# The start-up loads of a four-layer graph network: first matrix in thirds, adjacencies and vectors issued by ScalarE's queue

**Profiler page.** How to read it: one execution, slowest core, us unless ns; L and a number is a source line. 1 busy time by engine, 2 the same in 40 slices (tenths; PEclk the granted TensorE clock), 3 DMA queues, 4 the chain that set the end, 5 groups by cost and what they waited for, 6 DMA issues and landing times.

```text
span 394.6 us, 7052 instructions; the slowest of 8 cores (392.6 to 394.6 us)
## 1 busy us (share of the span) xinstructions
PE 372.7 (94%) x2208; PEld 297.9 (76%) x2208; DVE 276.1 (70%) x1084; ACT 235.8 (60%) x749; POOL 178.2 (45%) x251
## 2 busy tenths in 40 slices
PE   2899999999999999999999999999998799999985
PEld 1667858665778899898998998988896486767654
DVE  6839475769877887786676767777632956686794
ACT  3458886988743464546564434645456488578781
POOL 5230536386752556553563432666211145425452
PEclk9999999999999999999999999999999899999999
DMA  7931038021000033040050030030010000000011
GB/s 204 200 113 57 0 69 122 33 61 63 2 0 0 2 84 78 0 122 0 2 151 11 1 120 2 2 101 2 0 60 2 1 1 2 0 22 22 20 42 61
DMA packets 13076, 18.08 MB, mean 46 GB/s; under 512 B 880, under 2 KB 13040, under 8 KB 13040
## 3 DMA queue, kind: packets, MB, share of 16 engines
q1 hardware_dynamic: 12896, 17.44, 17.3%
q10 hardware_dynamic: 144, 0.20, 0.1%
HBM read 16.06 MB, written 1.57 MB: 45 GB/s over the span
## 4 chain that ended last, share of the span: by engine, by line
PE 82%; ACT 5%; DMA 5%; DVE 2%; issue 2%; POOL 1%; SPq 0%; POOLq 0%; DVEq 0%
PE bank L312 17%; PE bank L314 16%; PE bank L313 16%; PE bank L420 9%; DMA weights<-weight 5%; PE bank L564 5%; PE bank L445 4%; PE bank L579 4%; PE bank L577 4%; PE bank L459 3%; ACT kT L688 2%; PE bank L555 2%; ACT probs L697 2%; ACT probsT L706 1%; PE bank L372 1%
## 5 line engine op out<-in xcount | busy, mean ns | idle before, releaser
L312 PE MATMUL bank<-weights_high,odd_high 128*128 128x384 f32 x240 | 91.9, 383 | 0.0
L697 ACT ACTIVATE probs<-probs,neg_row_max 128x128 f32<-128x128 f32 x192 | 75.0, 397 | 12.3 <-DVE row_abs L1069 12.0
L313 PE MATMUL bank<-weights_low,odd_high 128*128 128x384 f32 x240 | 80.5, 335 | 0.0
L920 POOL TENSOR_TENSOR probs<-probs,inv_kept 128x512 f32<-128x512 f32 x44 | 45.6, 1063 | 77.2 <-DVE inv_kept L1077 77.2
L314 PE MATMUL bank<-weights_high,odd_high 128*128 128x384 f32 x216 | 72.6, 336 | 0.0
L420 PE MATMUL bank<-kT,qT 128*128 128x512 f32 x96 | 51.1, 625 | 3.3 <-DVE neg_row_max L1059 3.3
L312 PEld LDWEIGHTS bank<-weights_high,odd_high 128*128 128x128 f32 x240 | 45.2, 189 | 4.8 <-issue 1.8
L1059 DVE CUSTOM_DVE_ANT_0 probs<-adj,bank 128x128 f32<-128x128 f32 x192 | 43.2, 282 | 8.0 <-PE bank L420 7.8
L313 PEld LDWEIGHTS bank<-weights_low,odd_high 128*128 128x128 f32 x240 | 45.3, 189 | 3.0
L314 PEld LDWEIGHTS bank<-weights_high,odd_high 128*128 128x128 f32 x216 | 40.6, 188 | 0.0
L1180 DVE TENSOR_TENSOR qT<-bank,vectors 128x384 f32<-128x384 f32 x48 | 26.6, 555 | 17.7 <-PE bank L314 17.6
(11 more groups left out here) (109 smaller groups left out, 852.9 us busy)
## 6 DMA issues: line engine op xcount, KB each, us to landing
weights<-weight SPq DMA_DIRECT2D x17, 576.0 KB, 4.9
vectors<-vector SPq DMA_DIRECT2D x19, 192.0 KB, 7.3
x<-x_in SPq DMA_DIRECT2D x8, 192.0 KB, 6.9
y_out<-x SPq DMA_DIRECT2D x8, 192.0 KB, 1.9
adj<-adj_in SPq DMA_DIRECT2D x2, 256.0 KB, 10.1
consts<-consts_in ACTq DMA_DIRECT2D x1, 192.0 KB, 3.5
```

The lines of the kernel that those rows point to most:

```text
L312: pe.matmul(to, left_high, right_high, start=c == 0, stop=False)
L313: pe.matmul(to, left_high, right_low, start=False, stop=False)
L697: ins = act.activation(probs[:, a % 2, h], probs[:, a % 2, h], ACT.Exp, scale=-1.0, bias=neg_row_max[:, a % 2, h:h + 1], accum_out=row_sum ...
L920: pool.tensor_tensor(probs[:, a % 2, at], probs[:, a % 2, at], inv_kept[:, a % 2, at].unsqueeze(2).to_broadcast([128, PER_CHUNK, NODES]), ...
```

**Starting point.**

- median of 3 runs: 398.37 us (395.98 to 398.55)
- profiled execution: 396.39 us, span 394.6 us (core 7; cores 392.6 to 394.6)
- TensorE busy: 372.7 us, 94%
- VectorE, ScalarE, GpSimd busy: 276.1, 235.8, 178.2 us
- granted clock, means of the cores: 0.995 to 1.000
- DMA: 18.08 MB, mean 46 GB/s over the span
- chain that ended last: TensorE 82%, ScalarE 5%, DMA 5%, VectorE 2%

**Task.**

```python
h = jnp.maximum(_layernorm(x, axis=-1), 0.0)
x = x + _L0_gnn_ref(h, adj, adj, Wq, Wk, Wv, bv, Wo, bo)   # attention, biased by adj + adj
# convolution: softmax(h h^T / sqrt(d)) * adj, rows normalised, then
ctx = (attn * upper) @ (h @ Wl.T + bl) + diag * (h @ Ws.T + bs) + (attn * lower) @ (h @ Wr.T + br)
# a layer norm and relu behind it; the last layer is attention with bias adj
# attention:
q = (x @ Wq.T).reshape(b, n, 12, 32); k = ...; v = (x @ Wv.T + bv)...
scores = jnp.einsum('bqhd,bkhd->bhqk', q, k) * scale + bias
out = jnp.einsum('bhqk,bkhd->bqhd', softmax(scores), v).reshape(b, n, h) @ Wo.T + bo
```

**Patch.** Matrix 0 is loaded by three DMAs, one for each 128 of its rows, with a semaphore each; VectorE rounds and splits each third by itself, between the pieces of hT, and TensorE waits for the third that it needs. The loads of the adjacencies and of the first pass's vectors move from SyncE to ScalarE, which issues them behind the normalisation of the first four graphs (the second half of the adjacencies behind the vectors and the rounding of hT). On SyncE matrix 2 now stands ahead of graphs 4 to 7.

```diff
--- before.py
+++ after.py
@@ -137,6 +137,9 @@
         weight_loaded = [sem(f"weight_loaded{s}") for s in range(SLOTS)]
         weight_rounded = [sem(f"weight_rounded{s}") for s in range(SLOTS)]
         weight_split = [sem(f"weight_split{s}") for s in range(SLOTS)]
+
+        first_loaded = [sem(f"first_loaded{k}") for k in range(CHUNKS)]
+        first_rounded, first_split = sem("first_rounded"), sem("first_split")
         out_stored = sem("out_stored")
         bn_done, mv_done, var_done, pow_done, rstd_done, h_made = (
             sem(s) for s in ("bn_done", "mv_done", "var_done", "pow_done", "rstd_done", "h_made"))
@@ -233,7 +236,8 @@
             return i % SLOTS
 
         def uses_of_slot(i):
-            return i // SLOTS + 1
+
+            return i // SLOTS + (1 if slot(i) else 0)
 
         block = ctx.enter_context(nc.Block())
 
@@ -241,7 +245,9 @@
         def _(sp):
             def load_weight(i):
                 p = max(q for q in range(PASSES) if FIRST_MATRIX[q] <= i)
-                if i >= RAW:
+                if i == RAW:
+                    sp.wait_ge(first_split, CHUNKS)
+                elif i > RAW:
 
                     sp.wait_ge(weight_split[slot(i - RAW)], uses_of_slot(i - RAW))
                 sp.dma_start(weights[:, i % RAW],
@@ -255,22 +261,16 @@
             def load_x(b):
                 sp.dma_start(x[:, b], x_in[b]).then_inc(x_loaded[b], 16)
 
-            def load_adj(half):
-                at = slice(half * GROUP, half * GROUP + GROUP)
-                sp.dma_start(adj[:, at], adj_in[at].rearrange("b n d -> n b d")).then_inc(adj_loaded[half], 16)
-
             load_x(0)
             load_x(1)
             load_x(2)
             load_x(3)
-            load_weight(0)
+            for k in range(CHUNKS):
+                sp.dma_start(weights[:, 0, k], weights_in[0][0][k * 128:(k + 1) * 128]).then_inc(first_loaded[k], 16)
             load_weight(1)
+            load_weight(2)
             for b in range(GROUP, GRAPHS):
                 load_x(b)
-            load_adj(0)
-            load_vectors(0)
-            load_weight(2)
-            load_adj(1)
             load_weight(3)
             load_weight(4)
             load_weight(5)
@@ -376,9 +376,12 @@
             def project_chunk(n, w, m, to, made):
 
                 i = FIRST_MATRIX[pass_of_attention(GROUP * n)] + w
-                wait_weight(i)
+                if i > 0:
+                    wait_weight(i)
                 at = slice(m * 128, (m + 1) * 128)
                 for c in range(CHUNKS):
+                    if i == 0:
+                        pe.wait_ge(first_split, c + 1)
 
                     pe.wait_ge(hT_kept, CHUNKS * n + c + 1)
                     mm = product(to[:, :], weights_high[:, slot(i), c, at], weights_low[:, slot(i), c, at],
@@ -838,9 +841,15 @@
             act.dma_start(consts[:], consts_in).then_inc(consts_loaded, 16)
             for b in range(GROUP):
                 normalise(b, b)
-            round_hT(0, 0)
-            round_hT(0, 1)
-            round_hT(0, 2)
+            for half in range(2):
+                at = slice(half * GROUP, half * GROUP + GROUP)
+                act.dma_start(adj[:, at], adj_in[at].rearrange("b n d -> n b d")).then_inc(adj_loaded[half], 16)
+                if half == 0:
+                    round_hT(0, 0)
+                    round_hT(0, 1)
+                    round_hT(0, 2)
+                    for v, vec in enumerate(vectors_in[0]):
+                        act.dma_start(vector(0, v), vec.partition_broadcast(128)).then_inc(vectors_loaded[0], 16)
             round_weight(1)
             for m in range(CHUNKS):
                 keep_q(0, m)
@@ -1018,10 +1027,12 @@
                 if r is not None:
                     moments_of(r, r % GRAPHS)
 
-            def round_weight(i):
-                s = slot(i)
-                dve.wait_ge(weight_loaded[s], 16 * uses_of_slot(i))
-                dve.tensor_copy(flat(weights_high[:, s]), flat(weights[:, i % RAW])).then_inc(weight_rounded[s], 1)
+            def split_first_third(k):
+                dve.wait_ge(first_loaded[k], 16)
+                dve.tensor_copy(weights_high[:, 0, k], weights[:, 0, k]).then_inc(first_rounded, 1)
+                dve.wait_ge(first_rounded, k + 1)
+                dve.tensor_tensor(weights_low[:, 0, k], weights[:, 0, k], weights_high[:, 0, k].bitcast(F32),
+                                  ALU.subtract).then_inc(first_split, 1)
 
             def split_weight(i):
                 s = slot(i)
@@ -1311,10 +1322,11 @@
             dve.memset(kT_halves[:, 1], 0.0).then_inc(keys_zeroed_dve, 1)
             for b in range(GROUP):
                 moments_of(b, b)
-            round_weight(0)
-            split_weight(0)
+            split_first_third(0)
             split_hT(0, 0)
+            split_first_third(1)
             split_hT(0, 1)
+            split_first_third(2)
             split_hT(0, 2)
             split_weight(1)
             for b in range(GROUP, GRAPHS):
```

**Estimate beforehand.** The prediction took TensorE to be what everything waits for in the first 30 us; 0.8 + 0.1 - 0.2 = 0.7 us of gain turned 398.4 into 397.6 us, range 395.6 to 400.0 us.

**Effect.** Change in run time: +1.7%.

The kernel after took 404.07 us (median of 4 runs, 403.34 to 405.45) against 397.75 us before: ratio 1.0169, interval 1.0122 to 1.0216. It is slower by about 6.3 us. Times in this document are medians of all runs of a kernel, a few of which were in a slower state of the chip (427 to 450 us); every ratio compares fast runs alone, with the kernel before measured beside them. The profiled execution has a span of 403.6 us (core 2; cores 397.8 to 403.6) where the one before had 394.6 us. The one after is the slowest of its four runs (405.45 us) and the one before is faster than its median (396.39 us), so the two spans lie further apart than the medians. TensorE's busy time hardly moved, from 372.7 to 375.0 us; what grew is its idle time, all at the start.

The account below looks back on a forecast made before the run.

Parts of the forecast that it names:

- there at about 20 us: Third matrix's load at the start: asked for at about 15 us, perhaps 5 us with competing loads, landed at about 20 us.
- the sum: Gain in the first 30 us: 0.8 for key copies, plus 0.1 off the first wait, minus 0.2 for VectorE's pieces, 0.7 us.
- The 0.8 us of waiting go: TensorE's wait for ScalarE's key copies: ScalarE rounds the third matrix before the first key chunk is ready, saving 0.8 us.
- The strongest way to slower: Second four graphs' loads wait behind the third matrix; landing at 26 us, keys and scores start 3 us late: 401 us.
- The wait of 1.1 us: TensorE's early wait for the transposed activations' first low half: stays, ending with the activations' rounding; at best 0.1 us comes off.
- 0.26 and 0.46 us: VectorE's rounding and splitting time per third of the first matrix, taken from the whole matrix's 0.76 and 1.36 us.
- forecast 14.9 us: Time when VectorE has split the last third of the first matrix, freeing the third matrix's buffer, instead of 12.2 us.
- later work is shifted and not changed: Everything after the kernel's start: shifted, not shortened, so 398.4 becomes 397.6 us.

**Why the prediction was wrong.**

The forecast was 397.6 us, a gain of 0.7 us; the time is 404.07 us, 1.7% above before, outside the range of 395.6 to 400.0 us.

**The main cause, as measured.** Two things add up: on the slowest core they brought graphs 4 to 7 in at 28.1 us and matrix 2 at 27.6 us. First, the loads of graphs 4 to 7 now stand on SyncE's queue behind matrix 2, which waits until the last third of matrix 0 is split; VectorE must take these graphs' moments before it copies the first keys. With only this order put back the kernel took 399.8 us, so it costs 1.0% (1.0169 of the kernel before against 1.0068); what was left there was matrix 2, which landed at 26.2 us and made TensorE wait for 3.2 us. Second, the two vectors are read as one row 128 times over, and these slow reads were moved from 8 to 12 us, in front of matrix 2 and of the graphs. With nothing changed but the source of the vectors, 128 distinct rows, the kernel took 399.06 us, so the slow reads cost 1.2%. With the old order and distinct rows together it took 395.42 us, 0.6% below the kernel before. In the kernel before, the graphs had been asked for ahead of the vectors, and the slow reads cost 0.4% there: 395.79 us with distinct rows. So nearly all of the 0.6% comes from the distinct rows, and the thirds and the move of loads to ScalarE are worth nothing that can be told from the noise.

**The step that failed: "there at about 20 us".** I gave matrix 2, asked for at 15 us, 2 to 3 us by its bytes at 190 to 283 GB/s, and 5 us with the vectors and adjacencies beside it. It took 12.4 us and landed at 27.6 us, and the graphs, for whose late request the sum had no term, landed behind it. The rate was taken from stretches in which other loads moved. The vectors were counted as bytes, and by bytes they are small (two of 0.2 MB); by time they, with the second half of the adjacencies, filled the 16 DMA engines from 15 to 20 us. The warning was in the trace of the kernel before: the same matrix, asked for at 12.19 us, landed at about 24.3 us, 12.1 us for 0.59 MB, and between 15 and 20 us the DMA engines were busy for 85% of their time and moved only 115 GB/s (a piece of the chain of waits; then a window of 5 us, with the DMA share and GB/s last):

```profile
12.19 12.07 DMA weights<-weight
```

```profile
15.00:20.00 5.00, 5.00 (x17) 3.95 (x17) 3.89 (x21) 0.94 (x2) 2.79 (x8) 1.00 0.85 115
```

I put the 12 us down to what stood ahead in the queue. With matrix 0 in thirds and nothing else changed, matrix 2 was asked for 2.4 us later and could be rounded at the same time as before (24.29 and 24.28 us), which also shows that its landing was not set by its request.

**"The 0.8 us of waiting go": the other way.** On the slowest core TensorE's wait before the third key chunk became 7.6 us. It ends only when two engines have copied keys out of the bank, ScalarE, which first rounds matrix 2, and VectorE, which first takes the moments of graphs 4 to 7. The sum counted ScalarE alone, and the change made both late. VectorE was the later: on all eight profiled cores TensorE went on 1.50 us after VectorE began its copies, and ScalarE had begun 3.3 to 3.4 us before VectorE. So a matrix 2 at 20 us would not have saved the forecast: with distinct rows it could be rounded at 21.7 us, and TensorE still paused for 3.5 us until the graphs were through VectorE.

**The strongest way to slower was the right path, at a chance far too small.** The prediction named it beside its sum: the graphs may land at 26 us, keys and scores start 3 us late, and the time be 401 us. They landed from 28.1 us, VectorE's key copy started 8.2 us late (32.02 for 23.84 us), and the scores 8.8 us late, so its 401 us were too low by 3 us. The chance of slower by over 1% was put at 0.04. The slack was my own figure: graphs asked for at 15 us that had to be through VectorE by 23.84 us, with everything in between resting on the failed estimate of how fast the queue drains.

**Not foreseen: the clock.** In the pause, with TensorE idle since 25.94 us, its granted clock fell from 1.00 to 0.50 of full speed, 2.4 to 1.2 GHz. It was low from about 28 us to past 38 us, and the next nine matmuls took 3.98 us instead of 2.17 us: 1.8 us of the 8.8. The Trainium skill, page "TensorE: Matmul & The Clock Gate", Part 1, says that the gate follows how busy the array has been; this trace agrees, the clock fell after TensorE had stood idle and rose again once it worked. Not every pause cost clock: with distinct rows alone, core 0 paused for 2.8 us and its granted clock stayed at 1.00.

**What held.** The wait of 1.1 us for the first low half of the transposed activations stayed at 1.1 us. Splitting matrix 0 in thirds cost nothing measurable: alone it gave 397.06 us, ratio 0.9992 (0.9968 to 1.0015), though each third took 0.35 and 0.56 us and not the 0.26 and 0.46 us that I had divided out, and the last was ready at 15.2 us for a forecast 14.9 us. That later work is shifted and not changed held too, with the other sign: 8.8 us late at the first scores, 9.0 us at the end of the profiled span.

**What stays open.** The slow reads cost 0.4% in the kernel before and 1.2 to 1.3% after the change. Part of that may be where the vectors were moved in time, and part the move to another queue; no run put them on ScalarE's queue at the old time. That ScalarE's queue as such does harm is unlikely, since with distinct rows and the old order of the graphs the loads on it cost nothing (395.42 against 395.79 us).

**What to carry to other kernels.**

Before a load is moved, its time from issue to landing in the trace should be compared with its bytes over the rate; where it is several times longer, something else holds the DMA engines, and that has to be found first (here, small loads that read one row for every partition). A load placed behind one that waits for a buffer inherits that wait, so whatever the in-order consumers need early goes ahead of it. A pause of several microseconds on TensorE can cost more than itself: behind the 7.6 us here the matmuls ran at half the clock.

**What the runs showed of the hardware.**

- One row read 128 times, on all 8 cores, is slow per packet. With the source alone changed to 128 distinct rows, the two vectors landed in 3.7 us instead of 9.2 us (medians). Between 15 and 17.5 us of the kernel after, 63 packets took 110.9% of 16 engines' 2.5 us, 44.4 us in all or 0.70 us each. With distinct rows, between 12.5 and 15 us, it was this:

```profile
q10 hardware_dynamic: 275, 0.35, 70.9%
```

  That is 28.4 us for 275 packets, 0.10 us each (some of them of the adjacencies). Whether the cost comes from the 128 reads of one core, or from two or more cores that read at the same time, was not tried.
- Slow loads on one queue can hold up the other. On the slowest core SyncE's queue moved no packet from 15 to 20 us, while ScalarE's filled the engines. On seven other cores it moved between nothing and 0.71 MB in that time. The Trainium skill, page "DMA: Bandwidth & Descriptors", section "Issuing engines are not separate DMA queues", says that loads issued by different engines run on the same 16 DMA engines and interleave. The traces agree: with distinct rows and the old order both queues moved side by side from 15 to 17.5 us (50.2% and 47.9% of the engines' time). On the slowest core of the kernel after they did not share equally, with one queue alone for 5 us. SyncE itself was also held there: its four loads of graphs took it 7.27 us to issue, against 3.81 us before.
- What the slow reads cost differs from core to core and from run to run, and the metric is the slowest core. In the profiled executions the pause of the kernel after was 3.0 us on its best core (span 397.8 us) and 7.6 us on its worst (403.6 us). The kernel before ranged over 396.16 to 400.4 us in 19 runs; with distinct rows, measured beside it, it ranged over 395.62 to 396.21 us in 10.
